# Six heads of a decoder layer on Trainium2: the mask as a whole-number multiplication on GpSimd

## The chip, the cores and the metric

The kernel runs on all 8 cores of one Trainium2 chip. Each core has a matrix engine (TensorE, PE in the profile), VectorE (DVE), ScalarE (ACT), GpSimd (POOL) and SyncE (SP), which here only issues DMAs. The engines share the core's SBUF. PSUM holds the results of matmuls. The metric is the device time of one execution on its slowest core, in microseconds (us).

## What is computed

A decoder layer on 16 sequences of 256 tokens with 256 features: self-attention with one head, cross-attention with 16 heads of 16 dimensions and a mask, and a mixture of 8 experts of which each token takes two. Cut to what matters here:

```
scores = einsum('bhqd,bhkd->bhqk', query, key_) / sqrt(DK)
scores = where(mask == 0, -1e9, scores)
attn = softmax(scores, axis=-1)
x = einsum('bhqk,bhkd->bhqd', attn, value)
```

The same 256x256 mask serves all sequences and all heads.

## The kernel before

Each core takes two sequences (batches 0 and 1), so it has 32 heads of cross-attention, numbered 0 to 31, in eight groups of four. Every engine runs an instruction list written out by hand; semaphores join them. Self-attention and the projections come first. Then a loop over steps 0 to 41 runs on all engines at once:

- in step `i` TensorE makes `scores(i)`, the 256x256 scores of head `i` with queries on the partitions. VectorE's `head_max(i)` adds the mask `maskN` and takes the row maximum. TensorE may start `scores(i)` only when `head_max(i-2)` is done.
- eight steps later TensorE makes `scoresT(i)`, the same scores with the keys on the partitions. A row of the stacked operands subtracts the maximum, and a product of `maskT` with an identity adds the mask: two products of the head and two of the mask, in turn. ScalarE's `softmax(i)` takes the exponential into one of eight `probs` buffers.
- once in four steps TensorE turns the maxima of a group (`work("max", g)`, line 1348), ScalarE rounds them and SP sends them to the row of the stack. One step after that comes `attend(g)` (line 1468), which multiplies the probabilities of group `g` by the values. `attend(g)` stands at the end of step `4g + 13`: `attend(2)` in step 21, after `scoresT(13)`.
- between them stand other pieces of work, by tables (`DURING`, and `during` on ScalarE and VectorE). VectorE's `centroid_squares` is in step 18. In step 31 stands the output projection of batch 0, in step 36 its transposition `x3T`. VectorE normalises that batch in steps 31 and 33.

After the loop come the experts. Their weights pass through one staging buffer, `raw_experts`, in four parts: SP loads a part, ScalarE or VectorE rounds it, GpSimd's `split_experts(i)` makes its low part. SP loads part `i` only after `split_experts(i-1)`. VectorE rounds part 3 in step 40, just ahead of `gate_weights(0)`, and TensorE transposes the gates (line 1378) before it goes on with the experts.

GpSimd's list around the change is: `centroid_norms`, which waits for VectorE's step 18, then the low part of the routing weights `cwT_lo` (both needed only in step 37), `split_experts(1)`, `root(2, 0)` and `inverse_norm(0)` for the last normalisation of batch 0, `split_experts(2)`, `split_experts(3)`. ScalarE's `copy_mask` takes the turned mask out of PSUM before the loop.

Of the kernel before, what the change touches and what calls it, by code (L numbers as in the profile page):

```python
# [11 lines left out]
ALU = mybir.AluOpType  # L12
ACT = mybir.ActivationFunctionType
# [4 lines left out]
I32 = mybir.dt.int32  # L18
# [4 lines left out]
P = 128  # L23
S = 256
T = S // P
# [7 lines left out]
EPS = 1e-5  # L33
MASKED = -float(2 ** 32)
LOWEST = -3.0e38
INV_SQRT_D = 1.0 / 16.0
INV_SQRT_DK = 0.25
NORM_MAX = 1e12
# [7 lines left out]
STACK_END = (P - MROWS, P)  # L46

VW = 2 * DK
GROUP = 4
NGROUPS = NB * H // GROUP  # L50
NPROBS = 8

GROWS = 96
HEADS = NB * H
# [96 lines left out]
def wait(engine, semaphore, value):  # L151

    if value > 0:
        engine.wait_ge(semaphore, value)


def decoder_layer(nc, x, ctxT_in, mask, Wq, Wk, weights, w1, b1, w2, b2, cent, routes,
                  c_ident, c_onehot, c_cos, c_sin, out):
    with ExitStack() as stack:
        def sb(name, shape, dt=F32):  # L160
            return stack.enter_context(nc.sbuf_tensor(name, shape, dt))
# [5 lines left out]
        def bank(name):  # L167
            return stack.enter_context(nc.psum_tensor(name, [P, 2, 256], F32))

        def sem(name):  # L170
            return stack.enter_context(nc.semaphore(name))
# [3 lines left out]
        scoresT_ps = [bank("scoresT0_ps"), bank("scoresT1_ps")]  # L175
# [5 lines left out]
        ident_b = sb("ident_b", [P, P], BF16)  # L181
# [18 lines left out]
        logit_scale = sb("logit_scale", [2 * E, 1])  # L200
        maskN = sb("maskN", [P, T, S])
        maskT = sb("maskT", [P, T, S], BF16)
        dead = sb("dead", [P, T])
        alive_b = sb("alive_b", [P, T, P])
        carrier = sb("carrier", [P, 8])
# [32 lines left out]
        kstack = sb("kstack", [P, H, S], F32R)  # L238
        qstack = sb("qstack", [P, NB, H, S], F32R)
        vals = [sb(f"vals{b}", [P, T, H, VW]) for b in range(NB)]  # L240
        maxima = sb("maxima", [P, NB, T, H])
        mrow = sb("mrow", [GROUP, 2, S], F32R)
        probs = sb("probs", [P, NPROBS, T, S])
        att = sb("att", [P, GROUP, S])
# [85 lines left out]
        mrow_loaded = [sem("mrow_even_loaded"), sem("mrow_odd_loaded")]  # L330
        scoresT_ready = sem("scoresT_ready")
        probs_ready = sem("probs_ready")
        pv_done = sem("pv_done")
        att_copied = sem("att_copied")
        att_rec_ready = sem("att_rec_ready")
# [12 lines left out]
        def W(name, b):  # L348
            return work_ps[BANK[name, b]]
# [5 lines left out]
        def ready(engine, name, b):  # L355
            engine.wait_ge(work_ready[BANK[name, b]], TURN[name, b])

        def copied(engine, name, b):

            engine.wait_ge(work_copied[BANK[name, b]], TURN[name, b])  # L360

        def taken(ins, name, b):
            ins.then_inc(work_copied[BANK[name, b]], 1)

        def experts_parts(i):

            return [(t[:, i] if i < 2 else u[:, 4 * (i - 2):4 * (i - 1)]).rearrange("p a b -> p (a b)")
                    for t, u in zip(w1s, w2s)]
# [109 lines left out]
        def _(pool):  # L478
            g = nc.gpsimd
# [11 lines left out]
            def root(l, b):  # L491

                n = NB * l + b
                pool.wait_ge(ln_var, n + 1)
                g.tensor_tensor(rs0[:, n, 0:2], var[:, n, 0:2], power_c[:, 0:2], ALU.pow).then_inc(ln_power, 1)  # L495

            def inverse_norm(b):

                n = 2 * NB + b
                plain, exact, value = rs0[:, n, 2:4], rstd[:, n, 2:4], var[:, n, 2:4]  # L500
                done = [8 * b]

                def then(ins):

                    done[0] += 1
                    ins.then_inc(cosn_ready, 1)
                    pool.wait_ge(cosn_ready, done[0])

                then(g.tensor_tensor(plain, value, power_c[:, 0:2], ALU.pow))
                g.tensor_tensor(nw[:, n, 0, 2:4], plain, half_c[:, 0:2], ALU.mult)  # L510
                then(g.tensor_tensor(nw[:, n, 1, 2:4], plain, plain, ALU.mult))
                then(g.tensor_tensor(nw[:, n, 2, 2:4], nw[:, n, 1, 2:4], value, ALU.mult))
                then(g.tensor_tensor(nw[:, n, 1, 2:4], three_c[:, 0:2], nw[:, n, 2, 2:4], ALU.subtract))
                then(g.tensor_tensor(exact, nw[:, n, 1, 2:4], nw[:, n, 0, 2:4], ALU.mult))
                pool.wait_ge(ln_newton, 3 * n + 3)
                then(g.tensor_tensor(cosn[:, b, 0], exact, rstd[:, n, 0:2], ALU.mult))
                then(g.tensor_tensor(cosn[:, b, 1], cosn[:, b, 0], var[:, n, 0:2], ALU.mult))
                g.tensor_tensor(cosn[:, b, 2], cosn[:, b, 1], sixteenth_c[:], ALU.mult).then_inc(cosn_ready, 1)
# [6 lines left out]
            def low_part(dst, src, hi):  # L525
                return g.tensor_tensor(dst, src, hi.bitcast(F32), ALU.subtract)  # L526
# [47 lines left out]
            def split_experts(i):  # L574
                pool.wait_ge(experts_rounded, i + 1)
                hi, lo = experts_parts(i)
                low_part(lo, raw_experts[:], hi).then_inc(experts_split, 1)

            def low_gated(b, i):
                pool.wait_ge(gated_rounded, 4 * b + i + 1)  # L580
                k = slice(2 * i, 2 * i + 2)
                low_part(gated[b][1][:, k], hidden[b][:, k], gated[b][0][:, k]).then_inc(gated_split[b][i], 1)
# [59 lines left out]
            centroid_norms()  # L642
            pool.wait_ge(routes_rounded, 1)
            low_part(cwT[1][:], raw_routes[:], cwT[0][:]).then_inc(routes_split, 1)
            split_experts(1)
            root(2, 0)
            inverse_norm(0)
            split_experts(2)
            split_experts(3)
            for i in (0, 1):  # L650
# [7 lines left out]
        def _(act):  # L658
            a = nc.scalar
# [15 lines left out]
            def round_out(name, b):  # L675

                ready(act, name, b)
                hi, lo = parts_of[name][b]
                a.copy(hi[:], W(name, b)[:]).then_inc(rounded[name], 1)
# [47 lines left out]

            def copy_mask():
                ready(act, "maskT", 0)
                taken(a.copy(maskT[:], W("maskT", 0)[:]), "maskT", 0)  # L730

            def self_softmax(b):
# [6 lines left out]
            def softmax(i):  # L739
                act.wait_ge(scoresT_ready, i + 1)  # L740
                if i == 0:
# [3 lines left out]

                wait(act, pv_done, (i - NPROBS) // GROUP + 1)
                a.activation(probs[:, i % NPROBS], scoresT_ps[i % 2][:], ACT.Exp, scale=INV_SQRT_DK).then_inc(  # L747
                    probs_ready, 1)
# [45 lines left out]
            act.wait_ge(work_ready[BANK["wqk", 0]], TURN["wqk", 0])  # L794
            a.activation(wqk[0][:], W("wqk", 0)[:], ACT.Copy, scale=INV_SQRT_D).then_inc(wqk_rounded, 1)
            round_out("xT", 0)
# [87 lines left out]
        def _(dve):  # L884
# [152 lines left out]
            def head_max(i):  # L1037
# [6 lines left out]
                for t in range(T):  # L1044
                    ps = scores_ps[i % 2][:, t]
                    last = v.tensor_tensor_reduce(ps, ps, maskN[:, t], 1.0, LOWEST, ALU.add, ALU.max,  # L1046
                                                  maxima[:, b, t, h:h + 1])
# [77 lines left out]
            def add_experts(b, t):  # L1125
# [6 lines left out]
            dve.wait_ge(wqk_rounded, 1)  # L1132
            taken(v.scalar_tensor_tensor(wqk[1][:], W("wqk", 0)[:], INV_SQRT_D, wqk[0][:].bitcast(F32), ALU.mult,
                                         ALU.subtract), "wqk", 0)
# [84 lines left out]
        def _(pe):  # L1219
            t_ = nc.tensor  # L1220
# [217 lines left out]
            def scoresT(i):  # L1438

                b, h = divmod(i, H)  # L1440
                g = i // GROUP
                if i % GROUP == 0:
                    pe.wait_ge(mrow_loaded[g % 2], 16 * (g // 2 + 1))
                if i == 0:
                    pe.wait_ge(loaded["minus"], 16 * NB)
                    copied(pe, "maskT", 0)
                    pe.wait_ge(ident_rounded, 1)
                if i < 2:
                    wait(pe, work_copied[2 + i], USES_BEFORE[2 + i])
                wait(pe, probs_ready, i - 1)  # L1450
                for t in range(T):
                    t_.matmul(scoresT_ps[i % 2][:, t], kstack[0:STACK_END[b], h, t * P:(t + 1) * P],  # L1452
                              qstack[0:STACK_END[b], b, h, :],
                              start=True, stop=False)
                    last = t_.matmul(scoresT_ps[i % 2][:, t], ident_b[:], maskT[:, t], start=False, stop=True)  # L1455
                last.then_inc(scoresT_ready, 1)

            def attend(g):

                b, h0 = divmod(GROUP * g, H)  # L1460
                pe.wait_ge(probs_ready, GROUP * g + GROUP)
                if g % 2 == 0:
                    wait(pe, att_copied, g // 2)
                if g % (H // GROUP) == 0:
                    copied(pe, "values", b)
                for t in range(T):
                    for j in range(GROUP):
                        last = t_.matmul(pv_ps[VW * j:VW * j + VW, g % 2], vals[b][:, t, h0 + j, :],  # L1468
                                         probs[:, (GROUP * g + j) % NPROBS, t], start=t == 0, stop=t == T - 1)
                last.then_inc(pv_done, 1)  # L1470
# [97 lines left out]
```

## Time and profile before

| | |
|---|---|
| median of 3 runs | 128.24 us (127.73 to 128.50) |
| profiled execution, its own time | 126.76 us |
| its span on the slowest core (core 4) | 124.8 us |
| TensorE busy | 111.8 us, 90% |
| VectorE busy | 86.4 us, 69% |
| ScalarE busy | 67.2 us, 54% |
| GpSimd busy | 62.4 us, 50% |
| granted TensorE clock, mean | 1.000 |

The profile is of one execution on the slowest core. Times in it count from the first instruction. The execution's own time is 2.0 us longer than the span, for what lies around it. Busy shares are means over stages with different limits; what a stage is worth has to be read from its waits.

### The profile page before, as it was taken

To read this page: it belongs to the slowest core of one execution; us is meant where nothing else is said; L and a number is where in the kernel's file an instruction comes from. 1 tells how busy PE (TensorE), PEld (TensorE's weight loads), DVE (VectorE), ACT (ScalarE), POOL (GpSimd) and SP (SyncE) were. 2 spreads that over 40 slices of the span, in tenths; PEclk is the share of its full clock that TensorE was granted. 3 is DMA by queue.
4 is the path that set the end of the run, shared out by engine and by line. 5 is a ranking of instruction groups with operands and counts; after the bars stand their busy time and mean duration, and the time that the engine had idled before them with its cause. 6 is when DMAs were issued, how large, how long until landed. Compare 5 with 4: busy or idle time off the path is not lost.

```text
span 124.8 us, 2589 instructions; the slowest of 8 cores (123.0 to 124.8 us)
## 1 busy us (share of the span) xinstructions
PE 111.8 (90%) x866; PEld 89.8 (72%) x866; DVE 86.4 (69%) x369; ACT 67.2 (54%) x136; POOL 62.4 (50%) x85
## 2 busy tenths in 40 slices
PE   7997989978789879999989999989974997999991
PEld 2356768968659558678758778667774997899991
DVE  0165747899878979959669687662379698465942
ACT  4006794261576572476786754576363781458810
POOL 8637999355995499873065000188042378400000
PEclk9999999999999999999999999999999999999999
DMA  1899990004499940044310310000400000000202
GB/s 35 229 269 300 314 270 22 0 3 126 125 147 143 159 66 0 7 126 159 94 51 0 119 55 1 0 1 5 168 3 0 0 5 0 0 0 24 66 0 84
DMA packets 8012, 9.91 MB, mean 79 GB/s; under 512 B 1152, under 2 KB 6496, under 8 KB 8000
## 3 DMA queue, kind: packets, MB, share of 16 engines
q1 hardware_dynamic: 7728, 9.49, 31.0%
q10 hardware_dynamic: 272, 0.26, 0.8%
q8 instruction: 7, 0.11, 0.4%
q14 instruction: 5, 0.04, 0.1%
HBM read 6.02 MB, written 0.52 MB: 52 GB/s over the span
## 4 chain that ended last, share of the span: by engine, by line
PE 41%; DVE 23%; issue 13%; DMA 9%; ACT 7%; POOL 5%; SPq 0%; DVEq 0%; POOLq 0%
DVE scores_ps L1046 7%; DMA probs<-in_Wq 6%; PE scores_ps L1417 5%; PE scoresT_ps L1234 5%; PE work_ps L1250 4%; DVE maxima L1046 4%; PE scoresT_ps L1250 4%; DMA raw_experts<-in_w 3%; PE work_ps L1225 3%; PE scoresT_ps L1417 2%; PE work_ps L1417 2%; PE scores_ps L1234 2%; DVE kept L1090 2%; POOL qstack L526 2%; PE pv_ps L1291 2%
## 5 line engine op out<-in xcount | busy, mean ns | idle before, releaser
L1046 DVE CUSTOM_DVE_ANT_0 scores_ps<-scores_ps,maskN 128x256 f32<-128x256 f32 x64 | 25.4, 450 | 5.8 <-issue 5.4
L747 ACT ACTIVATE probs<-scoresT_ps 128x512 f32<-128x512 f32 x32 | 18.8, 596 | 10.8 <-PE scoresT_ps L1455 9.7
L1452 PE MATMUL scoresT_ps<-qstack,kstack 79*128 79x256 f32 (+1 forms) x64 | 17.8, 341 | 0.4 <-ACT probs L747 0.3
L1455 PE MATMUL scoresT_ps<-maskT,ident_b 128*128 128x256 bf16 x64 | 16.9, 284 | 0.0
L1291 PE MATMUL pv_ps<-const-bfloat16-1.0 128*128 128x512 bf16 x46 | 15.1, 448 | 0.8 <-PEq L1558 0.8
L1433 PE MATMUL scores_ps<-kstack,qstack 79*128 79x256 f32 (+1 forms) x64 | 15.3, 322 | 0.3 <-issue 0.3
L495 POOL TENSOR_TENSOR rs<-var,power_c 128x2 f32<-128x2 f32 x6 | 4.2, 701 | 19.1 <-DVE var L912 19.1
L1452 PEld LDWEIGHTS scoresT_ps<-qstack,kstack 79*128 79x128 f32 (+1 forms) x64 | 12.5, 196 | 1.4 <-ACT probs L747 0.8
L1433 PEld LDWEIGHTS scores_ps<-kstack,qstack 79*128 79x128 f32 (+1 forms) x64 | 9.8, 191 | 3.2 <-issue 2.5
L1046 DVE DVE_READ_ACCUMULATOR2_ANT maxima<- 128x1 f32 x64 | 9.0, 140 | 0.0
L1468 PE MATMUL pv_ps<-probs,vals 128*32 128x256 f32 x128 | 8.6, 385 | 0.0
L900 DVE BATCH_NORM_STATS2 stats<-xr 128x6 f32<-128x256 f32 x12 | 4.5, 418 | 5.8 <-issue 5.7
L1291 PEld LDWEIGHTS pv_ps<-const-bfloat16-1.0 128*128 128x128 bf16 x46 | 4.3, 112 | 5.6 <-issue 4.0
L1455 PEld LDWEIGHTS scoresT_ps<-maskT,ident_b 128*128 128x128 bf16 x64 | 6.2, 97 | 2.9
L489 POOL MEMSET qstack<- 128x2048 f32 x4 | 7.2, 1811 | 0.5 <-DVE rows L935 0.5
L526 POOL TENSOR_TENSOR qstack<-raw_experts,qstack 128x1024 fp32r<-128x1024 f32 x2 | 4.7, 2367 | 4.9 <-DVE qstack L1117 4.9
L526 POOL TENSOR_TENSOR wT_lo<-probs,wT_hi 128x512 fp32r<-128x512 f32 x5 | 6.4, 1293 | 0.7 <-ACT wT_hi L665 0.7
L1225 PE MATMUL work_ps<-ident,rows 128*128 128x128 f32 x32 | 4.8, 279 | 1.9 <-issue 1.1
L526 POOL TENSOR_TENSOR kstack<-probs,kstack 128x512 fp32r<-128x512 f32 x3 | 3.8, 1292 | 5.2 <-ACT kstack L792 5.2
L1225 PEld LDWEIGHTS work_ps<-ident,rows 128*128 128x128 f32 x32 | 3.5, 141 | 3.5 <-issue 2.6
L526 POOL TENSOR_TENSOR rope<-rope 128x256 fp32r<-128x256 f32 x6 | 4.4, 732 | 3.1 <-ACT rope L684 2.1
L1417 PE MATMUL work_ps<-qstack,kstack 128*128 128x256 f32 x24 | 5.3, 286 | 0.0
(299 smaller groups left out, 317.8 us busy)
## 6 DMA issues: line engine op xcount, KB each, us to landing
raw_experts<-in_w SPq DMA_DIRECT2D x4, 512.0 KB, 4.1
kstack<-rope SPq DMA_DIRECT2D x12, 128.0 KB, 4.8
probs<-in_weights SPq DMA_DIRECT2D x5, 256.0 KB, 7.9
qstack<-probs SPq DMA_DIRECT2D x6, 128.0 KB, 4.1
qstack<-rope SPq DMA_DIRECT2D x6, 128.0 KB, 3.2
xr<-in_x SPq DMA_DIRECT2D x2, 256.0 KB, 6.3
vals<-in_ctxT SPq DMA_DIRECT2D x2, 256.0 KB, 8.1
out_dram<-xr SPq DMA_DIRECT2D x4, 128.0 KB, 1.7
```

Of the source, the lines that this page charges most:

```text
L526: return g.tensor_tensor(dst, src, hi.bitcast(F32), ALU.subtract)
L747: a.activation(probs[:, i % NPROBS], scoresT_ps[i % 2][:], ACT.Exp, scale=INV_SQRT_DK).then_inc(probs_ready, 1)
L1046: last = v.tensor_tensor_reduce(ps, ps, maskN[:, t], 1.0, LOWEST, ALU.add, ALU.max, maxima[:, b, t, h:h + 1])
L1225: last = t_.transpose(dst[:, c, t * P:(t + 1) * P], src[:, t, c * P:(c + 1) * P], ident[:])
L1234: last = t_.matmul(dst, left, right, start=i == 0, stop=i == len(terms) - 1)
L1250: last = t_.matmul(dst[:, m], left[l][:, c, m * P:(m + 1) * P], right[r][:, c, :], start=(l, r, m, c) == (0, 0, 0, 0), stop=(l, r) == low ...
L1291: t_.matmul(pv_ps[:].rearrange("p a b -> p (a b)"), nc.const_aps.tensor(1.0, [P, P], BF16), nc.const_aps.tensor(1.0, [P, 2 * S], BF16), st ...
L1417: last = t_.matmul(W(f"out{t}", b)[:, 0], gated[b][part][:, e, t * P:(t + 1) * P], w[:, e, :], start=False, stop=(e, part) == SUMS[-1])
L1433: last = t_.matmul(scores_ps[i % 2][:, t], qstack[0:STACK_END[b], b, h, t * P:(t + 1) * P], kstack[0:STACK_END[b], h, :], start=True, stop ...
L1452: t_.matmul(scoresT_ps[i % 2][:, t], kstack[0:STACK_END[b], h, t * P:(t + 1) * P], qstack[0:STACK_END[b], b, h, :], start=True, stop=False)
L1455: last = t_.matmul(scoresT_ps[i % 2][:, t], ident_b[:], maskT[:, t], start=False, stop=True)
L1468: last = t_.matmul(pv_ps[VW * j:VW * j + VW, g % 2], vals[b][:, t, h0 + j, :], probs[:, (GROUP * g + j) % NPROBS, t], start=t == 0, stop=t ...
```

## The change

ScalarE's `copy_mask` first makes a second matrix, `keepT`, of whole numbers: one where a key may be seen and zero where it may not. For the heads in `POOLED` (8, 12, 16, 20, 24 and 28, the first head of six groups) TensorE leaves out the two mask products. The exponential is then not masked, and GpSimd multiplies the bits of the 128x512 probabilities, read as whole numbers, by `keepT` in place. `attend` waits for these multiplications up to its group.

```diff
+POOLED = (8, 12, 16, 20, 24, 28)
...
+        keepT = sb("keepT", [P, T, S], I32)
...
+            def keep_probabilities(i):
+
+                if i == POOLED[0]:
+                    pool.wait_ge(keep_made, 1)
+                pool.wait_ge(probs_ready, i + 1)
+                slot = probs[:, i % NPROBS].bitcast(I32)
+                g.tensor_tensor(slot, slot, keepT[:], ALU.mult).then_inc(probs_masked, 1)
...
             low_part(cwT[1][:], raw_routes[:], cwT[0][:]).then_inc(routes_split, 1)
+            keep_probabilities(8)
+            keep_probabilities(12)
+            keep_probabilities(16)
             split_experts(1)
+            keep_probabilities(20)
+            keep_probabilities(24)
             root(2, 0)
             inverse_norm(0)
+            keep_probabilities(28)
             split_experts(2)
             split_experts(3)
...
             def copy_mask():
                 ready(act, "maskT", 0)
+                a.activation(keepT[:], W("maskT", 0)[:], ACT.Copy, bias=1.0, scale=-1.0 / MASKED).then_inc(keep_made, 1)
                 taken(a.copy(maskT[:], W("maskT", 0)[:]), "maskT", 0)
...
                 for t in range(T):
-                    t_.matmul(scoresT_ps[i % 2][:, t], kstack[0:STACK_END[b], h, t * P:(t + 1) * P],
-                              qstack[0:STACK_END[b], b, h, :],
-                              start=True, stop=False)
-                    last = t_.matmul(scoresT_ps[i % 2][:, t], ident_b[:], maskT[:, t], start=False, stop=True)
+                    last = t_.matmul(scoresT_ps[i % 2][:, t], kstack[0:STACK_END[b], h, t * P:(t + 1) * P],
+                                     qstack[0:STACK_END[b], b, h, :],
+                                     start=True, stop=i in POOLED)
+                    if i not in POOLED:
+                        last = t_.matmul(scoresT_ps[i % 2][:, t], ident_b[:], maskT[:, t], start=False, stop=True)
                 last.then_inc(scoresT_ready, 1)
...
                 pe.wait_ge(probs_ready, GROUP * g + GROUP)
+                wait(pe, probs_masked, sum(h < GROUP * g + GROUP for h in POOLED))
```

GpSimd's instructions from the centroid norms to the last two splits of the experts' weights, before:

```order
57 L596 TENSOR_TENSOR logit_scale<-cent_n 8x1
58 L526 TENSOR_TENSOR cwT_lo<-raw_routes,cwT_hi 128x32
59 L526 TENSOR_TENSOR w1s_lo<-raw_experts,w1s_hi 128x1024
60 L495 TENSOR_TENSOR rs0<-var,power_c 128x2
61 L509 TENSOR_TENSOR rs0<-var,power_c 128x2
...
69 L518 TENSOR_TENSOR cosn<-cosn,sixteenth_c 128x2
70 L526 TENSOR_TENSOR qstack<-raw_experts,qstack 128x1024 x2
```

and of the change:

```order
57 L609 TENSOR_TENSOR logit_scale<-cent_n 8x1
58 L531 TENSOR_TENSOR cwT_lo<-raw_routes,cwT_hi 128x32
59 L590 TENSOR_TENSOR probs<-probs,keepT 128x512 x3
60 L531 TENSOR_TENSOR w1s_lo<-raw_experts,w1s_hi 128x1024
61 L590 TENSOR_TENSOR probs<-probs,keepT 128x512 x2
62 L500 TENSOR_TENSOR rs0<-var,power_c 128x2
63 L514 TENSOR_TENSOR rs0<-var,power_c 128x2
...
71 L523 TENSOR_TENSOR cosn<-cosn,sixteenth_c 128x2
72 L590 TENSOR_TENSOR probs<-probs,keepT 128x512
73 L531 TENSOR_TENSOR qstack<-raw_experts,qstack 128x1024 x2
```

Three multiplications (heads 8, 12, 16) stand ahead of `split_experts(1)`, whose output is `w1s_lo`; two (20, 24) ahead of `root(2, 0)`, whose output is `rs0`; the last (28) between `inverse_norm(0)` and `split_experts(2)`, the first of the two that write `qstack`.

ScalarE's instructions where the turned mask leaves PSUM, before:

```order
22 L706 CAST probs<-work_ps 128x256
23 L730 CAST maskT<-work_ps 128x512
24 L735 ACTIVATE rows,self_sum<-scoresT_ps,self_bias 128x256 x2
25 L679 CAST third_hi<-work_ps 128x512
26 L679 CAST second_hi<-work_ps 128x512
```

and of the change:

```order
22 L725 CAST probs<-work_ps 128x256
23 L749 ACTIVATE keepT<-work_ps 128x512
24 L750 CAST maskT<-work_ps 128x512
25 L755 ACTIVATE rows,self_sum<-scoresT_ps,self_bias 128x256 x2
26 L698 CAST third_hi<-work_ps 128x512
27 L698 CAST second_hi<-work_ps 128x512
```

One instruction of the same size stands ahead of the copy that frees the PSUM bank.

## Rows read from the trace of the kernel before

**Rows 1.** Who waited for whom on PE: us in total, times, longest.

```profile
PE work_ps L1378 <- DVE gates L1098: 2.3, 1, 2.3
PE work_ps L1250 <- ACT maskT L730: 0.8, 1, 0.8
```

**Rows 2.** The chain that ended last, 32 to 39 us: start, us, what.

```profile
32.51 0.50 ACT maskT L730
33.05 1.69 PE work_ps L1250 x12
...
35.87 0.57 ACT second_hi L679
...
36.74 0.59 ACT vals L711
37.37 1.72 PE work_ps L1250 x12
```

**Rows 3.** The chain that ended last, 80 to 96 us.

```profile
80.68 0.70 POOL rs L495
...
84.77 2.34 POOL qstack L526
87.13 4.10 DMA raw_experts<-in_w
...
91.95 2.48 DVE kept L1090 x4
...
95.17 0.40 PE work_ps L1378 x2
```

**Rows 4.** Timeline of ACT: start, us, instruction, idle before it and its releaser.

```profile
33.73 0.47 ACT L735 ACTIVATE rows<-scoresT_ps,self_bias 128x256 f32<-128x256 f32 x1 [0.73 <-DVE self_bias L959]
...
79.06 0.60 ACT L747 ACTIVATE probs<-scoresT_ps 128x512 f32<-128x512 f32 x1 [1.33 <-PE scoresT_ps L1455]
```

**Rows 5.** Timeline of PE, step 16: from `scoresT(8)` to the maxima.

```profile
57.65 0.28 PE L1452 MATMUL scoresT_ps<-qstack,kstack 79*128 79x256 f32 x1
...
58.15 0.38 PE L1348 MATMUL work_ps<-ident,maxima 128*4 128x128 f32 x2
```

**Rows 6.** Timeline of DVE: the end of `head_max(15)` and of `head_max(19)`.

```profile
57.82 0.14 DVE L1046 DVE_READ_ACCUMULATOR2_ANT maxima<- 128x1 f32 x1
...
62.72 0.13 DVE L1046 DVE_READ_ACCUMULATOR2_ANT maxima<- 128x1 f32 x1
```

**Rows 7.** Timeline of PE, steps 20 and 21: the maxima and `attend(2)`.

```profile
63.00 0.38 PE L1348 MATMUL work_ps<-ident,maxima 128*4 128x128 f32 x2 [0.32 <-DVE maxima L1046]
...
64.04 1.07 PE L1468 MATMUL pv_ps<-probs,vals 128*32 128x256 f32 x16
```

**Rows 8.** Timeline of POOL, steps 18 to 23.

```profile
62.14 0.55 POOL L588 TENSOR_TENSOR cent_n<-cent_n,power_c 8x1 f32<-8x1 f32 x1 [4.92 <-DVE cent_n L1175]
...
63.71 0.24 POOL L526 TENSOR_TENSOR cwT_lo<-raw_routes,cwT_hi 128x32 fp32r<-128x32 f32 x1
64.80 2.39 POOL L526 TENSOR_TENSOR w1s_lo<-raw_experts,w1s_hi 128x1024 fp32r<-128x1024 f32 x1 [0.84 <-ACT w1s_hi L673]
```

**Rows 9.** Costliest groups of the page: busy and mean ns of one.

```profile
L526 POOL TENSOR_TENSOR wT_lo<-probs,wT_hi 128x512 fp32r<-128x512 f32 x5 | 6.4, 1293 | 0.7 <-ACT wT_hi L665 0.7
```

**Rows 10.** Timeline of POOL: the mask made from whole numbers.

```profile
17.83 1.95 POOL L523 TENSOR_SCALAR maskN<-probs 128x512 f32<-128x512 int32 x1
```

**Rows 11.** Timeline of PE, step 36: the transposition `x3T`.

```profile
83.12 0.63 PE L1225 MATMUL work_ps<-ident,rows 128*128 128x128 f32 x4 [0.20 <-issue]
```

**Rows 12.** Timeline of all engines, around 92 us.

```profile
92.01 2.40 DVE L1090 SCALAR_TENSOR_TENSOR kept<-logit,top,expd 128x8 f32<-128x8 f32 x1
...
92.03 2.36 POOL L526 TENSOR_TENSOR qstack<-raw_experts,qstack 128x1024 fp32r<-128x1024 f32 x1 [4.93 <-DVE qstack L1117]
```

**Rows 13.** Stretches: length, busy of PE, PEld, DVE, ACT, POOL (instructions), PE clock, DMA share, GB/s.

```profile
92.00:96.00 4.00, 1.69 (x16) 1.51 (x14) 3.86 (x11) 0.87 (x4) 2.36 (x1) 1.00 0.00 0
96.00:100.00 4.00, 3.87 (x34) 3.69 (x33) 2.86 (x6) 3.16 (x7) 1.18 (x1) 1.00 0.00 0
```

More of the change, by code:

```diff
@@ L35 @@
 LOWEST = -3.0e38
+HIGHEST = float(2 ** 127)
 INV_SQRT_D = 1.0 / 16.0
@@ L332, in decoder_layer @@
         probs_ready = sem("probs_ready")
+        keep_made = sem("keep_made")
+        probs_masked = sem("probs_masked")
         pv_done = sem("pv_done")
```

## The prediction

> **What bounds the kernel now.** I read the waits of TensorE first, since it is busy for 90% of the span. Only one of its waits is long: 2.3 us for the gates, and one of 0.8 us is for the copy of `maskT`, which this change touches [rows 1]. Then I read the chain that ended last, at the places where the change adds instructions. At 32 to 39 us it runs through ScalarE's copy of `maskT` (0.50 us), the product that may take the freed bank at 33.05, and on to the self-attention of batch 1 at 37.37 [rows 2]. At 80 to 95 us it runs through GpSimd: `root(2, 0)` at 80.68, the small operations after it, `split_experts(2)` at 84.77 for 2.34, the load of the experts' part 3 for 4.10, VectorE's gates, and TensorE at 95.17 [rows 3]. So GpSimd is half idle over the span, but it has no slack here: what is put ahead of `split_experts(2)` delays the end. In between, the loop of steps is paced by TensorE and VectorE together. There GpSimd counts only if `attend` waits for it.
>
> **`keepT` on ScalarE: +0.49.** The new instruction is a 128x512 pass from PSUM like the copy behind it, which holds the chain for 0.50 [rows 2]. The copy frees the bank that the values' product (33.05) waits for; that pushes the transposition after it, its rounding (35.87), the copy of the values (36.74) and the product at 37.37 by the same amount [rows 2]. ScalarE's next instruction had been idle for 0.73 for VectorE [rows 4], so nothing else moves. Bounds: 0 if something later absorbs it, 0.6 if the two passes don't overlap. I take 0.49.
>
> **TensorE's own saving: about -0.07 of a possible 1.5.** From the start of `scoresT(8)` at 57.65 to the turning of the maxima at 58.15 there are 0.50 us for four products [rows 5], so the two mask products are worth 0.25, and six heads are worth 1.5. But all six are heads whose `scoresT` stands just ahead of a wait:
> - head 8 (step 16): the maxima need `head_max(15)`, whose last instruction ends at 57.82 + 0.14 = 57.96 [rows 6]. From such an end to TensorE's start it takes 63.00 - 62.85 = 0.15 [rows 6, 7]. They can't start before 58.11 instead of 58.15 [rows 5]: 0.04 saved. Head 16 has the same place in its step: 0.03.
> - head 12 (step 20): the maxima already wait 0.32 for VectorE [rows 7]: 0.
> - heads 20, 24, 28: 20 stands ahead of a transposition that waits for VectorE's normalised rows, 24 and 28 ahead of `x3T`, which starts at 83.12 after a wait of its own [rows 11] and hangs on the chain over `root(2, 0)`: 0.
>
> **The multiplication itself: K = 1.29 each.** No whole-number product stands in the trace. The nearest row is a two-input operation of the same 128x512 elements at 1293 ns, in floating point [rows 9]. The other neighbour reads whole numbers, has one tensor input and two operations, and takes 1.95 [rows 10]. I take the first, as it has the same number of inputs and of operations, and keep 1.95 as the other end. The Trainium skill ("GPSIMD Engine Reference", section Instruction dispatch) says that a two-input body on GpSimd is held at about 2.5 cycles an element by the one read port that both inputs share; by that rule the kind of number doesn't matter and the sum is the one with 1.29, by the row of 1.95 it is 2 us more. No run here shows a whole-number product yet.
>
> **Head 8, at `attend(2)`: +1.35.** Head 8's exponential is long done by step 21, but its multiplication stands behind `centroid_norms`, which waits for step 18. GpSimd starts those at 62.14 and ends `cwT_lo` at 63.71 + 0.24 = 63.95 [rows 8]. Then the multiplication runs until 65.24, and with 0.15 to TensorE `attend(2)` starts at 65.39, where it started at 64.04 [rows 7]. Behind it on TensorE are the next scores, and behind those VectorE and ScalarE: all of it moves. Each of these times moves by what came before (+0.45).
>
> **Heads 12, 16, 20: 0.** They have at least four steps until their `attend`. Head 16's multiplication holds `split_experts(1)` back, which ran at 64.80 [rows 8], until its exponential is there, some 5 us more. With it goes the load of part 2, but VectorE needs that part only in step 33, behind `root(2, 0)`. The cover is about 5 us.
>
> **Head 24, at `root(2, 0)`: +0.12.** Its exponential ends at 79.06 + 0.60 = 79.66 [rows 4], and up to 0.25 earlier without mask products. The multiplication then ends between 80.7 and 80.95; `root(2, 0)` stood ready at 80.68 [rows 3]. I take 0.12, and 0.8 with K = 1.95. `x3T` and the norms follow `root(2, 0)`, so this goes through.
>
> **Head 28, at `split_experts(2)`: +1.29.** Its exponential is done before `inverse_norm(0)` ends, so all of K stands between that and the split at 84.77 [rows 3]. SP loads part 3 when the split is done, VectorE rounds it when it has landed, and the gates come behind that on VectorE. The cost of the chain goes to the wait of 2.3 [rows 1], which becomes 3.6. `attend(7)` comes too late to wait for this multiplication. Behind 95.17 both batches' experts hang on the gates, and TensorE is busy for 3.87 of 4.00 us [rows 13], so I see nothing that gives it back.
>
> **Sum.** 0.49 - 0.04 + 1.35 - 0.03 + 0.12 + 1.29 = +3.2 us. The profiled execution took 126.76, so it would take about 129.9; the median of the runs stands 1.5 above it, at 128.24, and 128.24 + 3.2 gives **131.4**, 2.5% slower. With K = 1.95: 0.45 + 2.01 - 0.03 + 0.8 + 1.95 = +5.2, so 133.4. With no cost of `keepT`: 130.9. This kernel's runs tell about 0.5% (0.64 us) from no change.
>
> **The rivals.**
> - Whole numbers are slow on GpSimd, K = 1.95 or more. For it: the one row that reads them [rows 10]. Against it: that row also compares. 133.4, and each 0.1 of K is another 0.3 us.
> - The matrix clock falls. TensorE stood idle 2.3 us ahead of the gates and the granted clock stayed at 1.00, the 2.4 GHz level, in that stretch and in the next [rows 13]. The pause would be 3.6. At 1.2 GHz the 3.87 us of work in the next four [rows 13] would take twice as long: up to +3.9, so 135.3. The Trainium skill ("TensorE: Matmul & The Clock Gate", in its table of advice) warns that long pauses between matmuls drop the clock by half; by it this pause is a risk that the one before was not.
> - One of the two K on the path is given back, because the tail had another wait as long (after 95.17 some other engine). Against it: the only such wait of TensorE is the 2.3 itself [rows 1]. +1.9, so 130.1.
> - Faster: the mask products pay. If TensorE alone set the loop's pace, all 1.5 us would come back. With `keepT` and the 0.06 between 63.95 + 0.15 and 64.04, that is 0.55 + 2K - 1.5, which is a gain only for K below about 0.48. 1293 ns for as many elements [rows 9] speaks against it; at K = 0.1 it would be 0.75 faster, 127.5.
> - VectorE and GpSimd block each other in new places. At 92.01 an 8-column operation took 2.40 because GpSimd's split ran from 92.03 for 2.36 [rows 12]. The new multiplications could hold the small operations ahead of `root(2, 0)`: +0.3, so 131.7, which I count with the forecast's case.
>
> **How the numbers follow.** The forecast's case (K near 1.3, +2.8 to +3.8, 131.0 to 132.0) has 0.57. Slow whole numbers have 0.23, of which 0.05 lies above K = 2.2 (134.1). The clock has 0.07, a K given back 0.06, faster or no change 0.07. The range 130.0 to 134.2 leaves out the clock, the slowest K, and the cases below: about 2 in 10. Slower by over 0.5%: 0.93; within: 0.04; faster: 0.03.
>
> **What would show it.** `keepT` as a row of about 0.6 on ScalarE and TensorE's wait for `maskT` at 1.3 instead of 0.8. Six rows of GpSimd on `probs` at 1.29 each. A wait of TensorE ahead of `attend(2)`, about 1.3 long, for GpSimd; none ahead of the other groups. `split_experts(1)` about 5 us later than before, and the load of part 2 with it, with nobody waiting. `split_experts(2)` right behind head 28's multiplication, and TensorE's wait for the gates at 3.6. The clock at 1.00 throughout. I am wrong if the multiplication is not near 1.3, if `attend(2)` doesn't wait, or if the time from the gates to the end shrinks.

## The result and the profile after

The changed kernel is slower, by more than forecast:

| | before | after |
|---|---|---|
| median | 128.11 us (4 runs, 127.73 to 128.50) | 132.54 us (4 runs, 131.19 to 134.81) |
| ratio, 95% interval | | 1.031 (1.022 to 1.040) |
| profiled execution, its span | 126.76 us, 124.8 | 131.19 us, 129.2 |
| mean granted clock of the eight cores | 0.998 to 1.000 | 0.985 to 0.987 |

131.4 us was forecast, with 130.0 to 134.2 as the range. Medians are over all executions; the ratios leave out slow ones (one die disturbed, or over 1.5% above the fastest of the same kernel), and the comparisons of cores leave out those with a core whose clock is below 0.95 (here 134.81 for both). The slowest core of the profile after is core 3. TensorE's waits there answer to [rows 1] (who waited for whom: us in total, times, longest):

```profile
PE work_ps L1398 <- DVE gates L1118: 2.8, 1, 2.8
...
PE work_ps L1270 <- ACT maskT L750: 1.3, 1, 1.3
...
PE pv_ps L1490 <- ACT probs L767: 1.2, 1, 1.2
```

The first two are longer by 0.5 each than on the slowest core of before, and the third is new: `attend(2)` waits 1.2 us. On one and the same core the wait for the gates has grown more: its mean over the eight cores was 1.74 us and is now 2.62. The view puts the third down to ScalarE's exponential, but ScalarE's timeline has the ones of heads 10, 11 and 12 in one row that ends at 64.26, two microseconds before `attend(2)`, which needs no head beyond 11:

```profile
62.41 1.85 ACT L767 ACTIVATE probs<-scoresT_ps 128x512 f32<-128x512 f32 x3 [0.30 <-PE scoresT_ps L1476]
```

What did end last is seen in GpSimd's timeline (start, us, instruction, idle before it and its releaser), which answers to [rows 8] and [rows 3]:

```profile
63.34 0.55 POOL L601 TENSOR_TENSOR cent_n<-cent_n,power_c 8x1 f32<-8x1 f32 x1 [4.89 <-DVE cent_n L1195]
...
64.91 0.25 POOL L531 TENSOR_TENSOR cwT_lo<-raw_routes,cwT_hi 128x32 fp32r<-128x32 f32 x1
65.12 2.49 POOL L590 TENSOR_TENSOR probs<-probs,keepT 128x512 int32<-128x512 int32 x2
70.47 1.28 POOL L590 TENSOR_TENSOR probs<-probs,keepT 128x512 int32<-128x512 int32 x1 [2.86 <-ACT probs L767]
71.70 2.38 POOL L531 TENSOR_TENSOR w1s_lo<-raw_experts,w1s_hi 128x1024 fp32r<-128x1024 f32 x1
...
81.89 1.28 POOL L590 TENSOR_TENSOR probs<-probs,keepT 128x512 int32<-128x512 int32 x1 [5.00 <-ACT probs L767]
83.34 0.70 POOL L500 TENSOR_TENSOR rs<-var,power_c 128x2 f32<-128x2 f32 x1 [0.17 <-DVE var L932]
...
87.10 1.28 POOL L590 TENSOR_TENSOR probs<-probs,keepT 128x512 int32<-128x512 int32 x1
88.34 2.38 POOL L531 TENSOR_TENSOR qstack<-raw_experts,qstack 128x1024 fp32r<-128x1024 f32 x1
```

Head 8's multiplication is the first of the two that begin at 65.12, right behind `cwT_lo`, so it ends near 66.4. TensorE's timeline has `attend(2)` from 66.47:

```profile
64.20 0.38 PE L1368 MATMUL work_ps<-ident,maxima 128*4 128x128 f32 x2 [0.57 <-DVE maxima L1066]
...
66.47 0.85 PE L1490 MATMUL pv_ps<-probs,vals 128*32 128x256 f32 x12 [1.17 <-ACT probs L767]
...
98.31 0.39 PE L1398 MATMUL work_ps<-ident,gates 128*96 128x128 f32 x2 [2.81 <-DVE gates L1118]
98.46 0.36 PE L1254 MATMUL work_ps<-third_hi,w1s_hi 128*128 128x256 f32 x1
98.67 0.31 PE L1254 MATMUL work_ps<-third_lo,w1s_hi 128*128 128x256 f32 x1
98.78 0.41 PE L1254 MATMUL work_ps<-third_hi,w1s_lo 128*128 128x256 f32 x1
```

The last rows show what was not forecast: a product of the same size takes 0.31, then 0.41. The stretches (length, then busy time and instructions of PE, PEld, DVE, ACT, POOL, then PE's clock, DMA share, GB/s), beside [rows 13], give the reason:

```profile
96.00:98.00 2.00, 0.00 (x0) 0.00 (x0) 1.93 (x5) 0.00 (x0) 1.53 (x1) 1.00 0.00 0
98.00:100.00 2.00, 1.69 (x10) 1.72 (x11) 1.76 (x7) 1.10 (x3) 0.00 (x0) 0.69 0.00 0
100.00:102.00 2.00, 2.00 (x12) 2.00 (x11) 0.78 (x2) 0.64 (x2) 0.00 (x0) 0.50 0.00 0
102.00:104.00 2.00, 2.00 (x18) 2.00 (x18) 1.10 (x2) 1.81 (x4) 1.36 (x2) 0.95 0.00 0
```

After the pause of 2.8 us TensorE is granted half its clock, 1.2 GHz, until shortly behind 102: 12 matmuls in two microseconds, where the stretch behind it has 18. Such a fall happened once on every core of this execution. On seven cores it stands here, behind the gates; on core 0 it stands behind the new wait of `attend(2)` (the same view, core 0):

```profile
66.00:68.00 2.00, 2.00 (x20) 1.04 (x13) 0.03 (x2) 0.00 (x0) 0.85 (x1) 0.56 0.00 0
```

The new group of the page, which answers to [rows 9], has K (busy us, mean ns of one, idle before). Below it stands the chain that ended last, for [rows 3]:

```profile
L590 POOL TENSOR_TENSOR probs<-probs,keepT 128x512 int32<-128x512 int32 x6 | 7.6, 1274 | 9.4 <-ACT probs L767 9.4
```

```profile
83.34 0.70 POOL rs L500
...
87.15 1.24 POOL probs L590
88.38 2.35 POOL qstack L531
...
90.75 3.64 DMA raw_experts<-in_w
...
95.11 2.46 DVE kept L1110 x4
...
98.31 0.39 PE work_ps L1398 x2
98.71 1.13 PE work_ps L1254 x6
```

Head 28's multiplication stands in the chain, between the last small operation and `split_experts(2)`. Where the time went, read from both profiles, in us:

| stretch | before | after | forecast | measured |
|---|---|---|---|---|
| to the values' product (core 3) | 33.21 | 34.39 | +0.49 | +0.50 counted from ScalarE's first instruction on the mask (0.64 to 1.14); the rest lies ahead of the change |
| from there to `attend(2)` (mean of 8 cores) | 30.96 | 32.09 | +1.31 | +1.13 |
| `attend(2)` to `root(2, 0)` (7 cores) | 16.65 | 16.86 | +0.09 | +0.21 |
| `root(2, 0)` to `split_experts(2)` | 3.87 | 5.14 | +1.29 | +1.27 |
| that to the gates' transposition | 10.05 | 9.66 | 0 | -0.39 |
| that to the end | 29.6 | 29.6 (core 0); 30.5 to 31.2 | 0 | 0; +0.9 to +1.5 |

Core 0, whose clock fell elsewhere, ends as before, and its own fall makes its third row 18.14. So the last row of the table is the clock. The first four rows are the change's own steps. The -0.39 is not: it is the load of part 3, which took 3.03 to 3.64 us on the cores of this execution and 3.28 to 4.10 before. In the run with fillers below, whose chain up to the gates is the same, that stretch is 10.07 again.

### The profile page after: what moved, and what is told of

Same layout as the page of the kernel before. It is cut to its first block, busy times and chain, and to the rows that moved or that the text cites. A ratio compares the mean times of both kernels' runs of the same rounds, so it can differ in the third digit from the quotient of the medians.

```text
span 129.2 us, 2577 instructions; the slowest of 8 cores (126.7 to 129.2 us)
## 1 busy us (share of the span) xinstructions
PE 112.1 (87%) x854; PEld 90.3 (70%) x854; DVE 87.0 (67%) x369; ACT 67.8 (52%) x137; POOL 69.5 (54%) x91
## 4 chain that ended last, share of the span: by engine, by line
PE 38%; DVE 22%; issue 14%; DMA 10%; POOL 5%; ACT 5%; SPq 3%; DVEq 0%; POOLq 0%
DMA vals<-in_ctxT 7%; DVE scores_ps L1066 7%; PE scoresT_ps L1254 5%; PE scores_ps L1437 5%; PE work_ps L1270 4%; DVE maxima L1066 4%; PE work_ps L1245 3%; DMA raw_experts<-in_w 3%; PE scoresT_ps L1437 2%; PE scoresT_ps L1270 2%; PE work_ps L1437 2%; PE scores_ps L1254 2%; PE work_ps L1254 2%; DVE kept L1110 2%; POOL qstack L531 2%
## 5 line engine op out<-in xcount | busy, mean ns | idle before, releaser
L1472 PE MATMUL scoresT_ps<-qstack,kstack 79*128 79x256 f32 (+1 forms) x64 | 17.0, 332 | 0.3 <-ACT probs L767 0.3
L1476 PE MATMUL scoresT_ps<-maskT,ident_b 128*128 128x256 bf16 x52 | 13.7, 284 | 0.0
L1472 PEld LDWEIGHTS scoresT_ps<-qstack,kstack 79*128 79x128 f32 (+1 forms) x64 | 12.0, 194 | 1.4 <-ACT probs L767 0.8
L590 POOL TENSOR_TENSOR probs<-probs,keepT 128x512 int32<-128x512 int32 x6 | 7.6, 1274 | 9.4 <-ACT probs L767 9.4
L1245 PE MATMUL work_ps<-ident,rows 128*128 128x128 f32 x32 | 5.3, 296 | 3.4 <-issue 1.8
L531 POOL TENSOR_TENSOR kstack<-probs,kstack 128x512 fp32r<-128x512 f32 x3 | 3.8, 1288 | 5.9 <-ACT kstack L812 5.9
L531 POOL TENSOR_TENSOR wT_lo<-probs,wT_hi 128x512 fp32r<-128x512 f32 x5 | 6.4, 1288 | 0.9 <-ACT wT_hi L684 0.8
L1476 PEld LDWEIGHTS scoresT_ps<-maskT,ident_b 128*128 128x128 bf16 x52 | 5.0, 97 | 2.4
```

Source lines behind the costliest of these rows:

```text
L1245: last = t_.transpose(dst[:, c, t * P:(t + 1) * P], src[:, t, c * P:(c + 1) * P], ident[:])
L1472: last = t_.matmul(scoresT_ps[i % 2][:, t], kstack[0:STACK_END[b], h, t * P:(t + 1) * P], qstack[0:STACK_END[b], b, h, :], start=True, sto ...
```

## The experiments

The forecast was made for a clock that stays up. The experiments therefore read two things: the median of the runs, and the mean span of those cores whose granted clock stayed at 0.995 or more over their span. The second shows the change without the clock. For the kernel before it is 123.49 us (+-0.07, a 95% interval like those below, 387 core spans of these sessions). It is a little flattering where many cores fall, since those that don't are the ones whose load came early. "Before" is always the kernel before on the same chip.

**The masks left out, nothing added.** From the changed kernel everything that GpSimd and ScalarE gained is taken away (`keepT`, the multiplications, `attend`'s wait). The masks of the six heads are left out altogether.

```diff
-            keep_probabilities(8)
-            keep_probabilities(12)
-            keep_probabilities(16)
             split_experts(1)
...
-                a.activation(keepT[:], W("maskT", 0)[:], ACT.Copy, bias=1.0, scale=-1.0 / MASKED).then_inc(keep_made, 1)
...
-                wait(pe, probs_masked, sum(h < GROUP * g + GROUP for h in POOLED))
```

> Leaves out the mask of heads 8, 12, 16, 20, 24, 28 altogether: no mask products for them, no multiplication on GpSimd, no keepT, no waits. What is left of the change is TensorE's saving by itself. Theory (these heads stand ahead of waits for VectorE): 0.1 to 0.2 us faster than before, hardly to be told from no change. Rival (TensorE alone sets the loop's pace): 1.5 us faster, six times 0.25.

127.82 us against 127.73, a ratio of 1.001 (0.997 to 1.006); 123.54 +-0.15 on cores at full clock. Twelve fewer products on TensorE are worth nothing at these heads. In the profile, in the mean of the cores, the stretch to `attend(2)` is 30.92 instead of 30.96 and the next one 16.62 instead of 16.65, as small as the forecast had them.

**The same, with the second head of each group.** The edit above, and

```diff
-POOLED = (8, 12, 16, 20, 24, 28)
+POOLED = (5, 9, 13, 17, 21, 25)
```

> As the run with masks left out, but for heads 5, 9, 13, 17, 21 and 25, whose scoresT stands right ahead of attend, where VectorE sits idle for 1.06 us. Their masks are left out altogether. Theory: there TensorE alone sets the pace, so five of them give 0.25 each, 1.0 to 1.25 us faster than before (head 25 comes too late to count). Rival (the loop has slack on TensorE everywhere): no more than 0.2 faster, as with the other heads.

126.32 us against 127.73, 0.989 (0.982 to 0.996); 122.31 +-0.25 at full clock, 1.2 us less. As many products of the same kind, at heads whose `scoresT` stands in the step of an `attend`. There TensorE itself is waited for: before, VectorE is idle for 1.06 us while `attend(2)` keeps the next scores back.

```profile
65.59 0.43 DVE L1046 CUSTOM_DVE_ANT_0 scores_ps<-scores_ps,maskN 128x256 f32<-128x256 f32 x1 [1.06 <-issue]
```

The two stretches are 30.18 and 16.16 here, 0.78 and 0.49 less than before. Which heads are spared decides the gain, and the number of products doesn't.

**`keepT` alone.** The kernel before with the one instruction on ScalarE.

```diff
+                a.activation(keepT[:], W("maskT", 0)[:], ACT.Copy, bias=1.0, scale=-1.0 / MASKED).then_inc(keep_made, 1)
                 taken(a.copy(maskT[:], W("maskT", 0)[:]), "maskT", 0)
```

> The kernel before with the making of keepT on ScalarE alone; nobody reads it. Theory: the bank is freed 0.49 us later and the delay goes through: 0.5 us slower than before, TensorE's wait for maskT 1.3 instead of 0.8. Rival: something between 34 and 95 us absorbs it, no change in the time though the wait grows.

128.40 us against 127.73, 1.007 (1.003 to 1.011); 124.02 +-0.14 at full clock, +0.53. TensorE's waits show where (slowest core):

```profile
PE work_ps L1253 <- ACT maskT L733: 1.3, 1, 1.3
```

**Fillers in the gates' pause.** The changed kernel, with eight matmuls of 512 columns whose result nobody reads, queued ahead of the gates' transposition. (The lines that issue them are left out here.)

```diff
-WARM = {"warm0": 21, "warm1": 2, "warm2": 1, "warm3": 3}
+WARM = {"warm0": 21, "warm1": 2, "warm2": 1, "warm3": 3, "warm4": 8}
...
-AFTER = [("hidden0", 0), ("hidden1", 0), ("natural0", 1), ("natural1", 1), ("hidden2", 0), ("gatesT", 0),
+AFTER = [("hidden0", 0), ("hidden1", 0), ("natural0", 1), ("natural1", 1), ("hidden2", 0), ("warm4", 0), ("gatesT", 0),
```

> The changed kernel with eight matmuls of 512 columns that nobody reads put on TensorE ahead of its wait for the gates, so that it idles for about 1.1 us there and not 2.8. Theory (the pause drops the clock for some 3.4 us of work, worth 1.3 us): the granted clock stays at 1.00 behind the gates and the time is 1.3 us less than with the change, 131.2 by its median of 132.5, 3.1 above before. Rival (the clock follows from something else than the pause, such as the load of the whole chip, or the time behind the gates is longer for another reason): the clock still falls to 0.5 there and the time stays at 132.5.

130.45 us, 1.025 (1.019 to 1.030), where the changed kernel had 132.54. Only 8 of 48 core spans still have a fallen clock, against 22 of 24 in the other three executions of the changed kernel. In the profile all eight cores are at 1.000. The stretches of its slowest core, core 2:

```profile
96.00:98.00 2.00, 0.63 (x4) 0.16 (x3) 1.90 (x7) 0.00 (x0) 1.14 (x1) 1.00 0.00 0
98.00:100.00 2.00, 1.87 (x16) 1.69 (x17) 1.40 (x4) 1.28 (x4) 0.00 (x0) 1.00 0.00 0
100.00:102.00 2.00, 2.00 (x19) 2.00 (x18) 1.85 (x3) 1.54 (x4) 0.43 (x1) 1.00 0.00 0
```

and its waits:

```profile
PE work_ps L1400 <- DVE gates L1120: 1.4, 1, 1.4
...
PE pv_ps L1492 <- ACT probs L769: 1.2, 1, 1.2
```

The gates come no sooner, but the pause ahead of them is shorter and the work behind them runs at 2.4 GHz: 16 and 19 matmuls where the changed kernel had 10 and 12. At full clock the changed kernel's span is 126.83 +-0.23: 3.3 more than before, and 3.15 more than before with fillers of its own (123.68, below). This is the cost that the forecast summed to 3.2. From the gates' transposition to the end the profile has 29.6 us in the mean of the cores, where seven cores of the changed kernel had 31.0, so one fall costs 1.3 there.

**Head 8 earlier, head 28 later.** Two edits, each by itself:

```diff
+            keep_probabilities(8)
             centroid_norms()
...
-            keep_probabilities(8)
             keep_probabilities(12)
```

> The changed kernel with head 8's multiplication moved ahead of the centroid norms on GpSimd, where GpSimd sits idle and the exponential is there. Theory: the wait of 1.2 us ahead of attend(2) is gone and 1.1 us of the time with it: 131.4 where the change gave 132.5, and the clock still falls behind the gates. Rival (attend(2) waits for something that the move leaves): the wait stays and the time too.

```diff
-            keep_probabilities(28)
             split_experts(2)
+            keep_probabilities(28)
             split_experts(3)
```

> The changed kernel with head 28's multiplication moved behind split_experts(2), so that the load of part 3 starts earlier. Theory: the wait for the gates goes back from 2.4 to 3.0 us to what it was before (1.5 to 2.3), 1.25 us of the time go with it, and so does most of the fall of the clock, 1.3 us on cores that no longer have it: 130.0. attend(7) still doesn't wait. Rival (the load is not what the gates wait for): no change of the wait or of the time.

Head 8 first: 130.58 us against 128.02, 1.023 (1.018 to 1.028); 125.36 +-0.23 at full clock (14 spans only), 1.5 less than 126.83. The wait ahead of `attend(2)` is gone, and the stretch up to it is 30.86 instead of 32.09. The gates' wait is longer, 2.7 to 3.7, with a mean of 3.16 instead of 2.62. Nothing in the move accounts for that: TensorE and GpSimd both come sooner by the same amount, and what grew is the stretch from `split_experts(2)` to the gates, by a slower load of part 3 (10.20 instead of 9.66; with the fillers and without the move it was 10.07). On the slowest core:

```profile
PE work_ps L1398 <- DVE gates L1118: 3.7, 1, 3.7
```

34 of 48 core spans have a fallen clock. The median is 2.0 below that of the changed kernel.

Head 28 behind: 129.32 us, 1.014 (1.008 to 1.019); 125.37 +-0.24 at full clock, again 1.5 less. The gates' wait is back at 1.2 to 2.4, and 13 of 48 spans are fallen:

```profile
PE work_ps L1398 <- DVE gates L1118: 2.4, 1, 2.4
...
PE pv_ps L1490 <- ACT probs L767: 1.2, 1, 1.2
```

126.83 holds nearly all cores, late ones too, and these two means only the cores that didn't fall. By the last experiments such a difference is worth 0.2 to 0.3, so each move is worth 1.2 to 1.3. The profiles say the same: 32.09 - 30.86 = 1.23 for head 8, and 5.14 - 3.83 = 1.31 from `root(2, 0)` to `split_experts(2)` for head 28.

**All three moved.** Both edits, and `keepT` is made from `maskT` in SBUF, later, where ScalarE has nothing to hold back:

```diff
-                a.activation(keepT[:], W("maskT", 0)[:], ACT.Copy, bias=1.0, scale=-1.0 / MASKED).then_inc(keep_made, 1)
...
+            copied(act, "maskT", 0)
+            a.activation(keepT[:], maskT[:], ACT.Copy, bias=1.0, scale=-1.0 / MASKED).then_inc(keep_made, 1)
             centre(1, 1)
```

> Both moves, and keepT made later, from maskT in SBUF and in ScalarE's idle time ahead of the loop, so that the copy of maskT is not delayed. All six heads are still multiplied on GpSimd. Theory: of the 3.3 us there are left 0.2 to 0.5 (head 24 ahead of root(2, 0)), as the saving of TensorE by these heads is nothing: 127.9 to 128.3 beside 127.7 for the kernel before. Rival (GpSimd's multiplications also slow other engines through SBUF): over 128.7.

128.08 us against 128.02, 0.996 (0.989 to 1.002); 123.66 +-0.14 at full clock, +0.2. It does all that the changed kernel does, six multiplications included, and costs nearly what before costs. The three places were the loss but for 0.2, and these stand in the profile between `attend(2)` and `root(2, 0)`, 16.86 as in the changed kernel, where head 24's multiplication is. The waits are those of before, and `keepT` now stands at 40.8 on ScalarE:

```profile
PE work_ps L1399 <- DVE gates L1119: 1.5, 1, 1.5
...
PE work_ps L1271 <- ACT maskT L749: 0.8, 1, 0.8
```

```profile
40.80 0.63 ACT L858 ACTIVATE keepT<-maskT 128x512 int32<-128x512 bf16 x1
```

**The idea where it pays.** The whole computation again, with `keepT` late, and GpSimd masks heads that the second experiment found to count:

```diff
-POOLED = (8, 12, 16, 20, 24, 28)
+POOLED = (5, 9, 13, 17, 21)
...
+            keep_probabilities(5)
             g.memset(gates[:], 0.0).then_inc(vals_set, 1)
             g.memset(logits_s[:], 0.0).then_inc(vals_set, 1)
+            keep_probabilities(9)
             centroid_norms()
...
-            keep_probabilities(8)
-            keep_probabilities(12)
-            keep_probabilities(16)
+            keep_probabilities(13)
             split_experts(1)
-            keep_probabilities(20)
-            keep_probabilities(24)
+            keep_probabilities(17)
+            keep_probabilities(21)
             root(2, 0)
             inverse_norm(0)
-            keep_probabilities(28)
             split_experts(2)
```

> The idea of the change with other heads and places: heads 5, 9, 13, 17 and 21, whose scoresT stands right ahead of attend, each multiplied where GpSimd is idle, and keepT made late. Full result. Theory: five times 0.25 come back and GpSimd is never waited for: 1.2 us less than before, 126.5, as with those heads' masks left out. Rival (the multiplications bring waits or block VectorE): 127.5 or more.

126.59 us against 128.02, 0.990 (0.987 to 0.994); 122.21 +-0.17 at full clock, 1.3 less than before. 35 of 96 core spans are fallen. GpSimd's multiplications fit between its other work (slowest core),

```profile
55.32 1.28 POOL L590 TENSOR_TENSOR probs<-probs,keepT 128x512 int32<-128x512 int32 x1
56.55 0.42 POOL L654 MEMSET gates<- 128x384 f32 x1
...
58.45 1.27 POOL L590 TENSOR_TENSOR probs<-probs,keepT 128x512 int32<-128x512 int32 x1 [1.02 <-ACT probs L765]
```

and on TensorE the two score products stand together, with `attend(1)` right behind them:

```profile
57.30 0.40 PE L1472 MATMUL scoresT_ps<-qstack,kstack 79*128 79x256 f32 x2
57.62 1.07 PE L1490 MATMUL pv_ps<-probs,vals 128*32 128x256 f32 x16
```

**Fillers on both.** Five matmuls of 512 columns ahead of the gates' transposition, added to that kernel and to the kernel before:

```diff
-WARM = {"warm0": 21, "warm1": 2, "warm2": 1, "warm3": 3}
+WARM = {"warm0": 21, "warm1": 2, "warm2": 1, "warm3": 3, "warm4": 5}
```

> The version with heads 5, 9, 13, 17 and 21 multiplied on GpSimd, plus five matmuls of 512 columns that nobody reads ahead of the wait for the gates. Theory: in most executions the slowest core is one whose clock fell behind that wait (35 of 96 cores in the runs without them, 2 us each); with a shorter pause hardly any core falls, and the time is about 1.2 us less than the 126.6 of the version without: 125.3. Rival (the cores that fall do so for another reason, or the fillers delay the gates): 126.5 or more.

> The kernel before with the same five matmuls ahead of the wait for the gates, and nothing else. Theory: 17 in 23 of its executions had a core whose clock fell there, and those took 127.9 where the others took 126.5; without the fall the median is 126.6, 1.3 us less than before. Rival (the spread of the kernel before has another cause): no change.

With the five heads: 125.41 us against 127.80, 0.985 (0.979 to 0.991), the fastest kernel of the study. On the kernel before: 126.79, 0.994 (0.990 to 0.998). No core span had a fallen clock, 0 of 136. The spans at full clock are 122.54 +-0.22 and 123.68 +-0.17, 0.3 and 0.2 more than without. In the profiles the stretch from `split_experts(2)` to the gates (9.86 and 9.78, beside 9.79 and 10.05 without) and the one behind them (29.6) are hardly changed, so this looks like the late cores, which fell before and now count, and not like a cost of the fillers. So the fillers give back the clock, and the kernel before had the problem too. 93 of its 480 core spans in these sessions were fallen, with a mean of 125.69 instead of 123.49. An execution lasts as long as its slowest core: 13 executions without a fallen core took 126.49 on average, 47 with one or more took 127.89.

How much of this is the fall itself? In the profiles of four runs whose gates' wait is that of before (the masks left out, at the first heads of the groups and at the second ones; `keepT` alone; the idea where it pays) six of 32 cores fell behind the gates. They took 31.03 to 31.20 us from the gates' transposition to the end, where the others took 29.5 to 29.8: a fall costs 1.4 to 1.6 there. They had waited 2.0 us for the gates in the mean and the others 1.5. So at least a part of the 2.2 between fallen and other spans is that the cores which fall are mostly late already.

## Why the prediction was right where it was, and the step that failed

**The bound: right.** GpSimd half idle and yet without slack at the places where it feeds the load of part 3 and `attend(2)`: with the three places cleared, the same work costs +0.2 instead of +3.3.

**`keepT`, +0.49: right.** 0.50 in the profile, +0.53 alone. TensorE's wait went from 0.8 to 1.3 as said.

**TensorE's saving, 0.07 of 1.5: right.** The products left out alone gave 0.0 by the spans and 0.07 by the stretches of the profile, and at other heads 1.2. This was also the test of the faster rival.

**K = 1.29: right.** 1253 to 1282 ns, so the rival of slow whole numbers fell at once. The Trainium skill ("GPSIMD Engine Reference", Instruction dispatch) lets the shared read port set the time of a two-input operation; the trace agrees, with 1274 ns for whole numbers beside about 1290 for floating point.

**Head 8, +1.31: the mechanism right, the size 1.13 in the profile.** GpSimd ran `cwT_lo` and then the multiplication in exactly the order told. The wait is 1.17. The multiplication itself cost 1.23 (32.09 with it there, 30.86 with it earlier), 0.04 are the products, and 0.06 of `keepT`'s delay is made good on the way (30.90 with `keepT` alone, 30.96 before).

**Head 24, +0.12: off by 0.1, and the mechanism was another.** `root(2, 0)` did not wait for the multiplication but for VectorE. The multiplication held VectorE up: of two instructions of one kind the first took 0.42 while it ran, the other 0.16.

```profile
82.78 0.42 DVE L929 TENSOR_SCALAR var<-mv 128x2 f32<-128x2 f32 x1
83.11 0.16 DVE L932 TENSOR_SCALAR var<-mv 128x2 f32<-128x2 f32 x1
```

Where GpSimd has no multiplication at this place (the idea where it pays, core 4), the same first instruction takes 0.17:

```profile
78.06 0.17 DVE L929 TENSOR_SCALAR var<-mv 128x2 f32<-128x2 f32 x1
```

That is the smallest rival, put at +0.3, in the size of +0.2. The Trainium skill ("SBUF — State Buffer", Who interferes with whom) says that a `tensor_scalar` of VectorE can take the pair of ports that it shares with GpSimd and that the second comer is blocked; the trace agrees for this row, which goes on 0.25 longer while GpSimd's ends at 83.17.

**Heads 12, 16, 20: right.** `split_experts(1)` came at 71.70 instead of 64.80, of which some 2 us is what all had lost by then, and nobody waited.

**Head 28, +1.29: right**, 1.27. The gates' wait was forecast at 3.6 and was 2.8 on the slowest core and 2.4 to 3.0 on the others. It was forecast from core 4 of before, which had 2.3, the longest of its eight (1.5 to 2.3). In the mean of the cores it grew by 0.89: 1.27 less the 0.39 of the faster load. The load's time varies between executions, so those 0.39 are luck of this one and no K given back.

**The step that failed is the clock.** The prediction said that "the clock at 1.00 throughout" would show it right, held its fall for a rival with 0.07, and priced it at up to 3.9. It fell on all eight cores of the profile. The reason given was that a pause of 2.3 had left the clock at 1.00 in [rows 13]. That was one core of one execution, and one in which no core fell, as in 13 of the 60. The profile's own time of 126.76 stood 1.5 below the median, which the prediction took as an offset. That offset was the clock: 1.4 us lie between executions of before with and without a fallen core. So the kernel was already at the edge, and with the longer wait nearly every core falls (22 of 24 spans instead of 93 of 480). The price was 1.3, a third of the rival's: the fall lasted from about 98.8 to 102 and not through the whole stretch. The Trainium skill ("TensorE: Matmul & The Clock Gate", Why this matters for your kernels) warns that a long pause between bursts of matmuls drops the clock. The trace agrees in kind (0.69 and 0.50 behind 2.8 us), and the profiles have falls behind shorter waits too, down to 1.7 us.

The sum, then: 3.3 at full clock where 3.2 was forecast, and 4.4 between the medians (132.54 - 128.11). The remaining 1.1 is what the fall of nearly every core adds beyond what the kernel before pays for its own falls: fillers took 2.1 off the median of the one (132.54 to 130.45) and 1.0 off that of the other (127.80 to 126.79). The forecast had nothing for it. Its own case ended at 132.0, and the measured 132.54 lies in the stated range only because that was wide enough for slow whole numbers, which did not come. In this the range was lucky.

What stays open: why one core falls and its neighbour does not with much the same wait. The length of the wait is not all: with head 8 first the profile has the longest waits, 2.7 to 3.7, and fewer cores fell (34 of 48) than with the change (22 of 24), and a core with 2.87 kept its clock. Where the 8 falls left with fillers stand no profile shows; behind `attend(2)` is one candidate, as there core 0 of the changed kernel fell, and core 4 with head 28 behind. That VectorE's gates stand for 2.46 us in the chain while GpSimd's second `qstack` split runs, before and after, points to a further gain. It wasn't tried.

## What to carry to other kernels

An engine that is half idle has no slack where it stands ahead of a load or a product that the end hangs on: put added work behind such places in its queue. Leaving out products on the busiest engine pays only at those where that engine is waited for. Here the same saving at six heads was worth nothing at the first head of each group and 1.2 us at the second. Before relying on a clock that one profile shows at full, look at all cores of several executions. A profile that runs faster than the median can be the one without a fall, and a wait that is made longer may then cost a second time.

## What the runs showed of the hardware

- A two-input multiplication of whole numbers on GpSimd takes 1274 ns for 128x512, as much as a subtraction in floating point (1288 to 1293). The one-input operation with whole numbers in and two operations takes 1.94 to 1.95 us.
- Behind a pause of 2.8 us the granted clock fell to 0.50. The kernel before, with waits of 1.5 to 2.3 us in its profile, had 93 of 480 core spans fallen. With five unused 512-column matmuls in the pause it was 0 of 136, and the profiles show no cost of them (9.8 to 9.9 us to the gates and 29.6 behind them).
- Even a 128x2 operation of VectorE was held up by GpSimd's running one, 0.42 us instead of 0.17.
